# Graph network kernel: 152 key scatters issued after the weighted sum instead of during it and the tables

### What is the reference?

```python
x = _layernorm(x + _L0_gnn_ref(...))   # attention: per-edge scores, softmax by dst, weighted sum, @ W_proj
x = _layernorm(x + _L1_gnn_ref(...))   # h = x @ W.T + b; out = segment_sum(h[src] * norm, dst)
x = _layernorm(x + _L2_gnn_ref(...))   # two segment sums, @ weight1 and @ weight2
x = _layernorm(x + _L3_gnn_ref(...))   # attention over neighbours with a per-edge term

# end of _L0_gnn_ref
alpha = ex / (denom[edge_dst] + 1e-16)
attn = jax.ops.segment_sum(v * alpha[..., None], edge_dst, num_segments=N)
return attn.reshape(N, N_HEADS * HEAD_DIM) @ W_proj + b_proj
```

### What does the change do?

The scatters are dealt out anew. 56 instead of 104 go out during the tables and 90, as before, during the softmax; the weighted sum takes what is left after 64 + 24 + 64 = 152 are held back, that is 246 instead of 350. The held-back ones are issued during the product "proj" (64), the layer norm "ln0" (24) and the product "lin1" (64). `turn_keys` moves from behind the weighted sum to behind "lin1", just ahead of `expand_rows`.

```diff
-def layer_norm(nc, counts, D, K, name, out=None):
+def layer_norm(nc, counts, D, K, name, out=None, carrier=None, carried=0):
...
+            if carrier is not None:
+                @block.gpsimd
+                def _(pool):
+                    carrier.carry(pool, carried)
...
 CARRIED = 90
+LATER = 64, 24, 64
...
-                left = D.NG - carrier.sent
+                left = D.NG - carrier.sent - sum(LATER)
...
-                node_stage(nc, counts, D, K, "tables", C, K.w_tab, (C, 2 * C), feed, evict, tabS, carrier=carrier, carried=104)
+                node_stage(nc, counts, D, K, "tables", C, K.w_tab, (C, 2 * C), feed, evict, tabS, carrier=carrier, carried=56)
...
             weighted_sum(nc, counts, D, K, "ws0", 0, V, al, HEADS, acc, carrier)
-            turn_keys(nc, sem, D, K, KB, carrier)
...
-            node_stage(nc, counts, D, K, "proj", C, K.w_proj, (C,), feed, evict)
-        layer_norm(nc, counts, D, K, "ln0")
+            node_stage(nc, counts, D, K, "proj", C, K.w_proj, (C,), feed, evict, carrier=carrier, carried=LATER[0])
+        layer_norm(nc, counts, D, K, "ln0", carrier=carrier, carried=LATER[1])
...
-                node_stage(nc, counts, D, K, "lin1", C, K.w_l1, (C,), feed, evict, tab)
+                node_stage(nc, counts, D, K, "lin1", C, K.w_l1, (C,), feed, evict, tab, carrier=carrier, carried=LATER[2])
+                turn_keys(nc, sem, D, K, KB, carrier)
                 expand_rows(nc, counts, D, K, "ex1", t3, YB, XB)
```

### What did one profiled run look like?

How to read it: one execution, slowest core, us unless ns; L and a number is a source line. 1 busy time by engine, 2 the same in 40 slices (tenths; PEclk the granted TensorE clock), 3 DMA queues, 4 the chain that set the end, 5 groups by cost and what they waited for, 6 DMA issues and landing times. The chain is left out here.

```text
span 18902.1 us, 333620 instructions
## 1 busy us (share of the span) xinstructions
PE 11316.2 (60%) x72558; PEld 8597.6 (45%) x72559; DVE 10279.5 (54%) x36111; ACT 4453.3 (24%) x11901; POOL 9045.6 (48%) x10035
## 2 busy tenths in 40 slices
PE   6555555555544666666586666655555665557886
PEld 5333333333333555555475444442223554336776
DVE  9555555555551333333564777773345554777776
ACT  0111111111110222222211342005400112555665
POOL 0555666555562555555674344540263344553332
PEclk9676677666665666666555566765555555557887
DMA  9522222222213222222433698766642777885454
GB/s 378 209 64 64 64 63 64 64 67 61 63 58 64 56 57 57 57 57 57 73 58 36 227 307 283 216 190 215 200 127 69 222 230 222 262 259 178 172 172 140
DMA packets 2144090, 2589.10 MB, mean 137 GB/s; under 512 B 892242, under 2 KB 1761563, under 8 KB 2143939
## 3 DMA queue, kind: packets, MB, share of 16 engines
q1 hardware_dynamic: 1748902, 1741.10, 31.4%
q0 software_dynamic: 353792, 654.90, 11.7%
q10 hardware_dynamic: 41244, 191.56, 2.6%
HBM read 1738.16 MB, written 848.30 MB: 137 GB/s over the span
## 5 line engine op out<-in xcount | busy, mean ns | idle before, releaser
L565 POOL DMA_INDIRECT edges_by_dst<-rec,pos x1568 | 1538.0, 981 | 2027.1 <-DVE rec L500 1577.6
L983 POOL DMA_INDIRECT sc_rows<-src_table,sc_idx x1664 | 1581.7, 951 | 1470.2 <-DVE sc_tp L1081 820.7
L565 POOL DMA_INDIRECT edges_by_cell<-rec,pos x1568 | 1549.2, 988 | 528.9 <-issue 527.4
L1719 PE MATMUL ex_rows<-table,ex_oh 128*128 x6528 | 1177.8, 349 | 830.4 <-DVE ex_oh L1687 406.7
L1805 PE MATMUL gs_part<-gs_rows,gs_oh 128*128 128x192 bf16 x6528 | 1093.2, 329 | 789.5 <-DVE gs_oh L1778 403.9
L1033 PE MATMUL sc_loc<-dst_table,sc_ohT 128*128 x3328 | 772.2, 405 | 1137.7 <-ACT sc_ohT L999 1090.8
L1767 POOL DMA_INDIRECT gs_rows<-rows_by_src,chunk_read_by_src x1088 | 1072.3, 986 | 759.5 <-PE gs_part L1805 441.2
L2213 PE MATMUL at_part<-cell_edge_term,key_in_block 128*66 128x128 f32 x8704 | 1229.6, 306 | 251.0 <-issue 211.5
L1719 PEld LDWEIGHTS ex_rows<-table,ex_oh 128*128 128x128 bf16 x6528 | 755.2, 132 | 1252.9 <-issue 1213.7
L2213 PEld LDWEIGHTS at_part<-cell_edge_term,key_in_block 128*66 128x66 f32 x8704 | 1143.0, 159 | 326.4 <-issue 314.8
L529 DVE SCALAR_TENSOR_TENSOR junk<-rowb,keycol,earlier 128x128 f32<-128x128 f32 (+1 forms) x3136 | 1150.7, 413 | 199.5 <-issue 195.3
(11 more groups left out here) (394 smaller groups left out, 25919.0 us busy)
## 6 DMA issues: line engine op xcount, KB each, us to landing
ex_keys<-src_key_rows SPq DMA_DIRECT2D x1632, 128.0 KB
rows_by_src<-ex_stage SPq DMA_DIRECT2D x1088, 192.0 KB
rowb<-sort_key_rows SPq DMA_DIRECT2D x392, 512.0 KB
ex_keys<-dst_key_rows SPq DMA_DIRECT2D x1088, 128.0 KB
dst_rows_by_src<-patY ACTq DMA_DIRECT2D x1, 104448.0 KB
gs_rows<-dst_rows_by_src SPq DMA_DIRECT2D x544, 192.0 KB
scored_dst_rows_by_src<-patZ ACTq DMA_DIRECT2D x1, 71808.0 KB
scored_rows_by_src<-ex_stage SPq DMA_DIRECT2D x544, 132.0 KB
```

What stands on the lines that cost most here:

```text
L565: nc.gpsimd.indirect_dma_start(out=out, out_offset=bass.IndirectOffsetOnAxis(ap=pos[:, u, k, j:j + 1], axis=0), in_=row, in_offset=None).t ...
L983: nc.gpsimd.indirect_dma_start(out=rows[:, u, j, :], out_offset=None, in_=tabS, in_offset=bass.IndirectOffsetOnAxis(ap=idx[:, u, j:j + 1], ...
L1719: m = nc.tensor.matmul(rows[k][u % 2][r // 2][:, r % 2, 0:W], oh[k][:, u % 2, r * P:(r + 1) * P], t3[:, bass.ds(held[k][u], 1), :].rearran ...
```

### How long did it take before?

| | |
|---|---|
| time, median of 3 runs | 16228.7 us (16223.1 to 16231.29) |
| span of the profiled execution | 18902.1 us |
| mean granted TensorE clock, profiled | 0.647 of full speed |
| busy share: TensorE (PE), VectorE (DVE), ScalarE (ACT), GpSimd (POOL) | 60%, 54%, 24%, 48% |
| the key scatters (L1577) | 544, 609.1 us busy |

### What was predicted before the run?

The prediction took GpSimd's stream of additions and scatters to pace the weighted sum, with TensorE at half clock nearly level after the change. It summed -110 + 10 = -100 us to 16130 us, 8 times in 10 between 16080 and 16205 us.

### Did it help?

Faster: a run takes 0.65% less time than it did.

| | before | after |
|---|---|---|
| time, median | 16225.9 us (16220.21 to 16231.29) | 16113.85 us (16112.1 to 16125.1) |
| ratio | | 0.9935, 95% interval 0.9923 to 0.9947 |
| span of the profiled execution | 18902.1 us | 16123.4 us |

The kernel became 112 us faster; the prediction was 16130 us with a range of 16080 to 16205 us.

What follows compares the result with a forecast made beforehand.

Steps and rivals of the forecast that it cites:

- GpSimd bounds the weighted sum: Weighted sum: GpSimd sets the pace, its additions and scatters coming to 876 us of a stage of about 945 us.
- 104 scatters are worth at most 134 us: Weighted sum: 104 fewer scatters at 1.29 us each could save 134 us; only 110 us credited.
- priced an addition at 0.51 us: Weighted sum: each of GpSimd's 832 additions costs about 0.33 + 0.18 = 0.51 us with its gap, 424 us together.
- TensorE at half clock is the floor: Weighted sum: TensorE, busy 757.50 us at half clock, nearly level with GpSimd's 741 us after the change.
- The scatters of the two products hide: Projection and next layer's product: 64 scatters each need 83 us and hide while GpSimd is idle for 97 and 103 us.
- 10 us charged for all overruns: Late scatters: VectorE operations over whole tiles can hold a scatter up; 10 us charged in all.
- Tables gain nothing, the turning is moved and not shortened: Tables: the 48 scatters taken out were hidden, no gain; turning the keys changes place, not length.
- the sum -110 + 10: Whole kernel: weighted sum's credited gain plus the charge for held-up scatters, -100 us, giving about 16130 us.
- The forecast of a slowdown: Weighted sum gains only 40 us, VectorE holds up late scatters, three stages overrun 30 us each: 16280 us; chance slower 0.05.

### Why was the prediction right?

The main cause of the measured gain is that GpSimd's instruction stream, additions and key scatters in one queue, sets the pace of the weighted sum. With 104 of its 350 scatters gone this stage fell from 948.8 to 827.2 us, 121.6 us, while the kernel gained 112 us. (Stage lengths of the kernel before are read from a second profile of it, span 16234.9 us.) GpSimd's rows of the stage, first before, then after (busy us, mean ns of one, idle time just before them and what ended it):

```profile
L1577 POOL DMA_INDIRECT src_keys_by_src<-src_in_block,chunk_by_src x349 | 362.5, 1039 | 127.6 <-issue 99.4 <-POOL ws_other L1337 27.6 <-ACT ws_sums L1423 0.6
L1337 POOL TENSOR_TENSOR ws_other<-ws_other,ws_sums 128x68 f32 x832 | 326.6, 393 | 126.0 <-POOL ws_other L1337 116.3 <-ACT ws_sums L1423 4.6
```

```profile
L1343 POOL TENSOR_TENSOR ws_other<-ws_other,ws_sums 128x68 f32 x832 | 336.1, 404 | 133.3 <-POOL ws_other L1343 124.0 <-ACT ws_sums L1429 4.6
L1583 POOL DMA_INDIRECT src_keys_by_src<-src_in_block,chunk_by_src x245 | 252.2, 1030 | 99.5 <-issue 65.9 <-ACT ws_sums L1429 18.0 <-POOL ws_other L1343 15.6
```

Busy time and the idle time before it add up to 942.7 us before and 821.1 us after; with 6.0 us for clearing the second sums that is the whole stage both times. (One more scatter starts just after the stage's end.) Point by point:

- *GpSimd bounds the weighted sum.* Right. ScalarE waited 741.2 us in total for GpSimd's additions before and 606.4 us after. With every scatter left in place and only the turning of the keys moved, the time stayed (ratio 1.0001, interval 0.9991 to 1.0010).
- *104 scatters are worth at most 134 us; GpSimd would then need 741 us, just below TensorE's 757.50 us, so only 110 us are credited.* The 134 us was near: with the idle time before them the scatters took 138.4 us less (490.1 to 351.7 us). The reason for the discount was wrong. GpSimd did not come down to TensorE's level: it was taken up for all but 22.6 us of the 827.2 us, the waits for ScalarE (5.2 us before), and TensorE was busy for 742.48 us. The prediction had priced an addition at 0.51 us from one row; over all 832 it cost 0.54 us before and 0.56 us after. These additions took 16.8 us more than before (452.6 to 469.4 us; why is not shown), and 138.4 less 16.8 is the 121.6 us. That 110 us came near it is in part luck.
- *TensorE at half clock is the floor.* It is, but further down than the change went. The stage took 948.8 us with 350 scatters and 827.2 with 246; with 198, where the tables kept their 104, it took 789.2 us, and with none, where the 246 went to the next product, 773.9 us. So a scatter was worth 1.17 us, then 0.79, then 0.08 (15.3 us for 198). With 198 ScalarE's long wait is for TensorE (431.8 us) and no longer for GpSimd (30.9 us).
- *The scatters of the two products hide; 10 us charged for all overruns, as whole-tile VectorE operations hold scatters up.* For the layer norm the charge fits: it grew by 10.9 us. Two of its scatters took over 7 us each beside whole-tile operations, and the last ended 7.1 us after VectorE was done. The projection did not grow (92.4 us in both). The next product grew by 8.9 us in a way that the prediction did not count. Its scatters, the last at 8408.6 us, were out well before its end near 8437 us, but the stores of its table took 4.3 us to land instead of 1.9, and VectorE waited 17.5 us in total for a free staging buffer, while its wait for TensorE fell from 18.0 to 8.4 us. The size of this is not fixed: in the run with 198 scatters in the weighted sum, which has the same 64 in this product, it grew by 4.4 us.
- *Tables gain nothing, the turning is moved and not shortened.* Both right: the tables took 135.8 us with 104 and with 56 scatters, and the turning left 61.2 us in one place and put 60.4 us into another. What the prediction did not see is that moving these 48 had a price. They were free in the tables, and they took up room behind the weighted sum that 48 of its own scatters could have had: with them put back the weighted sum was 38.0 us shorter and the kernel's time 0.9915 instead of 0.9935 of that of the kernel before, each time measured beside it (the intervals of the two ratios overlap).

So the sum -110 + 10 holds two sizes that were off and cancel: by the profiles it is -121.6 + 19.8, with -0.8 for the turning -102.6 us, against -112 us by the times (interval -125 to -86 us). The main mechanism, GpSimd's queue, was right; that the sum came out so near is luck. The other 9 us lie in stretches that differ between profiles by more than that.

The forecast of a slowdown, in which the half-clock TensorE kept the gain of the weighted sum to 40 us and three stages overran by 30 us each, failed on both counts: the gain was 121.6 us, and the three grew by 0.0, 10.9 and 8.9 us.

The two scatter delays in the layer norm of the kernel after (start us, us, what, idle before):

```profile
8275.28 7.08 DVE L883 TENSOR_REDUCE ln_m<-x_nodes 128x104 f32<-128x6656 f32 x1 [0.32 <-PEq L787]
...
8277.14 0.96 POOL L1583 DMA_INDIRECT src_keys_by_src<-src_in_block,chunk_by_src  x1 [0.30 <-issue]
...
8282.20 0.96 POOL L1583 DMA_INDIRECT src_keys_by_src<-src_in_block,chunk_by_src  x1 [0.30 <-issue]
8282.40 0.21 DVE L884 TENSOR_SCALAR ln_m<-ln_m 128x104 f32<-128x104 f32 x1
8282.65 7.09 DVE L885 TENSOR_TENSOR x_nodes<-x_nodes,ln_m 128x6656 f32<-128x6656 f32 x1
8283.46 7.11 POOL L1583 DMA_INDIRECT src_keys_by_src<-src_in_block,chunk_by_src  x1 [0.30 <-issue]
```

```profile
8304.08 7.09 DVE L891 TENSOR_TENSOR x_nodes<-x_nodes,ln_v 128x6656 f32<-128x6656 f32 x1
8304.75 7.25 POOL L1583 DMA_INDIRECT src_keys_by_src<-src_in_block,chunk_by_src  x1 [0.30 <-issue]
...
8317.35 0.96 POOL L1583 DMA_INDIRECT src_keys_by_src<-src_in_block,chunk_by_src  x1 [0.30 <-issue]
8322.52 0.27 DVE L2496 TENSOR_TENSOR node_scale<-degrees 128x104 f32<-128x104 f32 x1 [11.35 <-PEq L879]
```

VectorE's last operation of the norm ends at 8311.2 us, but the next block begins only behind the last scatter, which ends at 8318.3 us: VectorE stands idle for 11.35 us, where the same gap was 0.32 us before. Of these, 4.2 us lie behind the last scatter's end; what fills them is not shown. The table's stores in the next product (DMA time to landing, min/median/max), kernel after and then before:

```profile
DMA to landing us min/median/max: 1.9/4.3/7.3
```

```profile
DMA to landing us min/median/max: 1.9/1.9/1.9
```

The waits of VectorE's first operation on a group of that product, again after and then before (us in total, times, longest us):

```profile
DVE table_rest L2531 <- DMA layer_table<-lin_stage: 17.5, 14, 3.8
```

```profile
DVE table_rest L2526 <- PE lin_prod L845: 18.0, 26, 3.7
```

### What carries over to other kernels?

Work that only has to be issued by some engine is not free in the shadow of a stage where that engine's queue sets the pace; find stretches where its busy time is near zero, and price what each can hold in its own length. Leave alone what already hides: the 48 scatters moved out of the tables bought nothing and used up such room. Price a queue from all its instructions and the gaps between them, not from one row: so counted GpSimd's stream filled the whole stage, where the prediction's sum came to 876 of about 945 us. The gain of relieving one engine ends at the next one's busy time, and bends before it: here a scatter was worth 1.17 us while GpSimd led, 0.79 us as TensorE came level, 0.08 us beyond. In a stretch that a whole-tile VectorE operation fills, and in one whose stores feed back into the next step, count what the added work delays and not only whether it fits.

### What did the runs show of the hardware?

A scatter issued by GpSimd takes 0.96 us beside a whole-tile VectorE TENSOR_REDUCE (one input, 7.08 us), but 7.11 and 7.25 us beside a TENSOR_TENSOR with two inputs (7.09 us): it ends 0.83 us after either of these, and VectorE itself is not slowed (7.09 us without scatters too). The Trainium skill, in "SBUF — State Buffer", section "Who interferes with whom", says that VectorE and GpSimd share a port pair that a VectorE instruction with two SBUF inputs holds against GpSimd's reads; the trace agrees in that the two-input operation stalls the scatter and the one-input reduction does not. The same section infers that such an operation would leave the issue of DMAs alone; for these indirect DMAs, whose indices lie in SBUF, it did not, and the measurement decides.

Nor was it expected that the stores of the next product's table would take longer to land, 4.3 us in the median instead of 1.9, while 64 scatters of 128 x 4 bf16 went out. Without scatters in that product, in the kernel before and in the one with only the turning moved, every store took 1.9 us; with the same 64 scatters there and 198 in the weighted sum the median was 4.1 us, with 310 there 3.1 us. So the delay comes with the scatters, though it does not grow with their number. The share of time of the DMA engines was 0.15 in that stretch before and after, so their mean load does not show it; which queue or engine held the stores was not tried.
